# Delta rule: the fourth key projection is issued in the joins instead of in the chunks, and the projections there stand one place earlier

## What was changed

Projection 7 (the fourth head of the keys) leaves the chunks. In the joins projection 4 is now issued ahead of `join_a`, 5 between `join_a` and `join_b`, 6 between `join_b` and `far_a`, and 7 in two halves where 6 had been. In the chunks 8 to 11 stand one place earlier, and the last place (between Y and U of chunk 2) is empty. The taps, convolutions and the order of the PSUM banks follow; the silu activations keep their places in the chunks.

```diff
-    JOINED = 7
-    AFTER_Y = (None, 8, 10, None)
-    AFTER_S = (7, 9, 11, None)
+    JOINED = 8
+    AFTER_Y = (None, 9, None, None)
+    AFTER_S = (8, 10, 11, None)
...
                 last.then_inc(r_joined, 1)
+                if more:
+                    tap(5, grp + 1)
                 act.wait_ge(diag_ready, grp + 2)
                 act.wait_ge(pairs_ready, SMALL * (grp + 1))
                 for j in range(NEARS):
                     last = nc.scalar.activation(Aqk[near(j), :, near(j)], Aqc[near(j), :, :], ACT.Copy)
                 last.then_inc(aqk_spread, 1)
                 if more:
-                    tap(5, grp + 1)
                     silu(4, grp + 1)
+                    tap(6, grp + 1)
...
                 if more:
-                    tap(6, grp + 1)
                     silu(5, grp + 1)
+                    tap(7, grp + 1)
...
                     if more and AFTER_Y[c] is not None:
-                        if c == 1:
-                            act.wait_ge(q_last, grp + 1)
                         tap(AFTER_Y[c], grp + 1)
...
                     if more:
+                        if c == 0:
+                            act.wait_ge(q_last, grp + 1)
                         if AFTER_S[c] is not None:
                             tap(AFTER_S[c], grp + 1)
...
-                join_a()
                 if more:
                     pe.wait_ge(k_loaded, 16 * (grp + 2))
                     project(4, grp + 1)
+                join_a()
+                if more:
+                    project(5, grp + 1)
                 join_b()
                 if more:
-                    project(5, grp + 1)
+                    project(6, grp + 1)
                 far_a(0)
                 far_a(1)
                 if more:
-                    project_part(6, grp + 1, 0)
+                    project_part(7, grp + 1, 0)
                 far_b(0)
                 far_b(1)
                 if more:
-                    project_part(6, grp + 1, 1)
+                    project_part(7, grp + 1, 1)
...
                 spread_r()
                 if more:
                     conv(4, grp + 1)
+                    conv(5, grp + 1)
                 for h in range(2):
                     dve.wait_ge(*YU.full(("far", grp, h)))
...
                 if more:
-                    conv(5, grp + 1)
+                    conv(6, grp + 1)
...
-                            conv((None, 7, 9, 11)[c], grp + 1)
+                            conv((None, 8, 10, 11)[c], grp + 1)
...
-                    if more and c < TPB - 1:
-                        conv((6, 8, 10)[c], grp + 1)
+                    if more and c < 2:
+                        conv((7, 9)[c], grp + 1)
```

## The computation

```python
# hidden_states (4, 512, 256), H = 16 heads, DK = DV = 128
q = short_conv(x @ Wq, conv_q)      # 4 taps along the tokens, then silu
k = short_conv(x @ Wk, conv_k)
v = short_conv(x @ Wv, conv_v)
q = l2norm(q) * SCALE
k = l2norm(k)
g_eff = -exp(A_log) * softplus(x @ Wf1 @ Wf2 + dt_bias)   # a decay for each key channel
beta = sigmoid(x @ Wb)
def step(S, inp):                   # over the 512 tokens
    S = S * exp(gt)[..., None]
    err = einsum('bhk,bhkv->bhv', kt, S)
    delta = bt[..., None] * (vt - err)
    S = S + kt[..., None] * delta[:, :, None, :]
    ot = einsum('bhk,bhkv->bhv', qt, S)
y = o * silu(x @ Wg + bg)
y = y * rsqrt(mean(y * y) + EPS) * norm_w
x = x + y @ Wo
```

## The kernel as it stood

| | |
|---|---|
| median of 3 runs | 995.39 us |
| profiled execution: time | 989.37 us |
| profiled execution: span of its slowest core (core 5) | 987.3 us |
| spans of the 8 cores | 961.9 to 987.3 us |
| mean granted TensorE clock of core 5 | 0.908 |
| busy in that span: PE, DVE, ACT, POOL | 834.8, 539.8, 445.3, 364.4 us |
| projections and other products into bankP from XT and W: L1022, x192 | 107.3 us busy |

### One profiled run, no edit

The page is one execution under the profiler, slowest core; times in us unless marked ns, Lnnn a source line. Parts: engine busy times, 40 slices in busy tenths (PEclk is TensorE's granted clock), DMA queues, the critical chain, the costliest instruction groups (busy, mean ns, idle before and its releaser), DMA issues. The chain is left out here.

```text
span 987.3 us, 22772 instructions; the slowest of 8 cores (961.9 to 987.3 us)
## 1 busy us (share of the span) xinstructions
PE 834.8 (85%) x9199; PEld 602.2 (61%) x9199; DVE 539.8 (55%) x1207; ACT 445.3 (45%) x1204; POOL 364.4 (37%) x328
## 2 busy tenths in 40 slices
PE   6567898969889688896968799559998999997998
PEld 4235666757567466674957556335565666666787
DVE  5866755679466676667614233368864333334211
ACT  4543564636556347463723322248862433333111
POOL 1549803598045962459702010466300000000122
PEclk9887888989799799999959789779998999997999
DMA  5267800088100761008190042167700044000560
GB/s 136 86 168 189 233 25 1 21 184 233 27 1 23 192 185 45 1 22 207 33 324 3 9 135 71 38 134 133 248 2 0 1 116 158 1 1 1 130 218 24
DMA packets 54599, 92.81 MB, mean 94 GB/s; under 512 B 7712, under 2 KB 24000, under 8 KB 54336
## 3 DMA queue, kind: packets, MB, share of 16 engines
q1 hardware_dynamic: 53840, 90.05, 33.8%
q0 software_dynamic: 384, 1.05, 0.3%
q10 hardware_dynamic: 272, 0.26, 0.1%
HBM read 85.42 MB, written 7.36 MB: 94 GB/s over the span
## 5 line engine op out<-in xcount | busy, mean ns | idle before, releaser
L713 POOL TENSOR_TENSOR KQ<-KT,dec 128x512 f32<-128x512 f32 x100 | 149.1, 1525 | 7.4 <-PE bankQ L1022 7.3
L1022 PE MATMUL bankP<-XT,W 128*128 128x512 f32 x192 | 107.3, 685 | 13.3 <-DVE VT L1397 7.8
L2186 POOL TENSOR_TENSOR e_sg<-e_sg,e_share 128x256 f32<-128x256 f32 x16 | 11.5, 725 | 207.0 <-DMA e_share_rem<-share 179.4
L887 ACT ACTIVATE R<-Rc 32x256 f32<-32x256 f32 x160 | 66.0, 412 | 29.8 <-DVE Rc L1564 27.8
L1022 PE MATMUL bankQ<-KQ 128*32 128x32 f32 (+2 forms) x2432 | 49.9, 214 | 29.9 <-issue 20.2
L769 POOL TENSOR_TENSOR yrs<-yms,mhalf 128x4 f32<-128x4 f32 x16 | 16.2, 1014 | 152.1 <-DVE yms L1418 152.1
L1022 PEld LDWEIGHTS bankQ<-KQ 128*32 128x32 f32 (+1 forms) x2432 | 44.2, 122 | 44.8 <-issue 31.2
L1022 PEld LDWEIGHTS bankP<-XT,W 128*128 128x128 f32 x192 | 36.4, 212 | 49.1 <-issue 28.3
L2831 ACT ACTIVATE c_s<-c_s,c_nmax 128x512 f32<-128x512 f32 x64 | 45.9, 717 | 24.1 <-DVE c_nmax L2909 24.1
L2126 PE MATMUL e_bank_up<-XT_hid,e_gu 128*128 128x256 f32 (+1 forms) x216 | 51.8, 398 | 2.1 <-DVE e_hT L2198 2.1
L2909 DVE CUSTOM_DVE_ANT_0 c_s<-c_bank_s,c_table 128x512 f32<-128x512 f32 x64 | 43.6, 685 | 9.5 <-PE c_bank_s L2743 8.0
(11 more groups left out here) (347 smaller groups left out, 2036.7 us busy)
## 6 DMA issues: line engine op xcount, KB each, us to landing
dec<-decay SPq DMA_DIRECT2D x128, 256.0 KB, 5.3
s_all<-in_L_ffn_all SPq DMA_DIRECT2D x9, 768.0 KB, 13.4
e_gu<-in_L_ffn_gate_up SPq DMA_DIRECT2D x9, 736.0 KB, 10.3
l_W<-in_L_ffn_kv_wT SPq DMA_DIRECT2D x8, 512.0 KB, 10.9
e_dn<-in_L_ffn_down SPq DMA_DIRECT2D x9, 384.0 KB, 10.0
W<-in_L_attn_Wv SPq DMA_DIRECT2D x4, 512.0 KB, 5.5
W<-in_L_attn_Wk SPq DMA_DIRECT2D x4, 512.0 KB, 7.9
W<-in_L_attn_Wq SPq DMA_DIRECT2D x4, 512.0 KB, 9.7
```

The source lines that it names most:

```text
L713: last = nc.gpsimd.tensor_tensor(out[:, v], a[:, v], b[:, v], ALU.mult)
L887: last = nc.scalar.activation(Qd[near(j), eight(h), near(j)], Rc[near(j), eight(h), :], ACT.Copy)
L1022: return nc.tensor.matmul(out, lhsT, rhs, start=first, stop=last)
```

## Forecast, written ahead of the run

TensorE was taken to set the pace where the change acts. 1.1 to 2.65 us more at each of three hand-overs (3.3 to 8 us), less about 2 us for the clock, left about +3.6 us: 999 us, range 991.5 to 1005.

## Timing with the edit

Change in run time: +0.85%.

The changed kernel takes 1001.58 us (median of 21 runs, the lowest 995.20), the kernel before 993.42 us in the same comparison (21 runs, the lowest 984.99). The ratio, which leaves out the slow executions (one die at a lower clock, or over 1.5% above the fastest), is 1.0085, with a 95% interval of 1.0062 to 1.0108: about 8.4 us slower. Its core 6 stands out: 1011.9 us, where the other seven take 972.4 to 996.2.

A forecast was written before the change was run, and what follows sets the result against it.

The forecast's parts named there:

- The other places were already filled, apart from waits of some tenths that stay: In the joins, only the place ahead of `join_a` hides a wait, 0.45 us; the other projection places gain no new waits.
- The clock term: In the joins, wide products ahead of small 32x32 ones may cut time at the lower clock: about 2 us taken off.
- The extra projection as a cost of 1.4 to 3 us: One projection more lengthens the joins by 1.4 to 3.0 us at each hand-over, after 0.45 us hidden ahead of `join_a`.
- the strongest way to the other side: Denser joins keep the higher clock: 4 us less in the first stretch, the same in the second, time about 991 us.
- The term of the chunks: In chunk 2, without the projection between Y and U, U starts some 0.35 us earlier; 1.5 us become a wait for R1.

## Afterwards

### Why the prediction was right on the outcome and wrong on its cause

The main cause: the changed kernel is 0.85% slower because the third projection that TensorE computes in each join (the joins are the steps that put the inverted blocks together) waits 0.80 us for its PSUM bank, and TensorE then runs the end of the joins and the start of the chunks at 1.2 GHz nearly everywhere (granted clock below 0.95 in 24 of 24 windows of 10 us, before in 11). With the convolution that frees the bank moved ahead, so that the wait is gone, the kernel took 0.9993 (0.9961 to 1.0025) of the time before. With the wait kept in length but filled by a product that nobody uses, it took 1.0022 (0.9991 to 1.0052). So about three quarters of the loss (0.63 of 0.85%, some 6 us of 8.4, known to within some 4 us) came back without the projection starting sooner: it is the clock and not the delay. The wait's own length is at most 3 x 0.8 = 2.4 us. A second wait, for VectorE's 64x64 operand `BY`, grew by 0.43 us in about half of the joins; moving the convolution ahead took that away as well, filling the bank wait did not.

- **The direction and the range held.** Forecast were 999 us and a range of 991.5 to 1005; measured were 1001.58 us, and 8.4 us over the kernel before instead of 3.6. That is in part luck: the loss was to come from work that nothing hides, with the clock giving some of it back, and it came from the clock.
- **"The other places were already filled, apart from waits of some tenths that stay" failed.** This took the places of the projections in the joins as free of new waits. The projections take two PSUM banks in turn, so the third one of the join needs the first one's convolution to be done. VectorE does that convolution behind a 1.7 us copy. Before the change the second projection of the join stood at that place, and its bank was that of a value projection, convolved long before. The order could be read from the code and the trace before: copy and convolution stand one behind the other there, 1.70 and 2.32 us. In the changed kernel they take 1.70 + 2.31 us, and `join_b` is done 0.80 us sooner.
- **The clock term had the wrong sign.** Taken off were 2 us, on the ground that a wide product ahead of the small ones would keep the clock up. That half is true: the early drop, 4 to 8 us after the last elimination level begins, goes from 4 or 5 of 10 joins to under 1 of 10. But with the wait come later ones: at 13 us 12 of 24 joins are at the lower level, where 6 were, and the window from 16 to 26 us is below a granted clock of 0.95 in 24 of 24 joins instead of 11. Together a join spends 9.0 us at the lower level instead of 5.6, the chunks 3.0 instead of 1.3. That is 5.1 us more at each hand-over, worth up to 2.6 us, or 7.7 us in all, where 2 us were taken off.
- **The extra projection as a cost of 1.4 to 3 us failed in sign too.** With one projection more in each join of the kernel before, and nothing else changed, the time fell to 0.9907 (0.9866 to 0.9947). In its joins the denser start gives back more at the clock than 1.9 us of work costs: they are 0.6 us shorter. This is the mechanism named as the strongest way to the other side, "the denser joins keep the higher clock". In the changed kernel the joins with the bank wait gone are 0.3 us longer than before (20.79 against 20.53 us), not 1.4 to 3. But that kernel reached 0.9993 and not 0.9907, though TensorE's products stand in the same order in its joins, so the bank wait is not all that keeps the changed kernel from this gain; what else does is open.
- **The term of the chunks held in its mechanism.** With one projection taken out of chunk 2, the product U was to start 0.35 us earlier behind VectorE's R1, for which it waits; it starts 0.34 us earlier. TensorE waits 1.22 us there, not 1.5. With the bank wait gone the chunks take 35.25 us instead of 35.96, so 0.7 us are won at each hand-over, twice the term; the other half isn't traced. In the changed kernel as it is the mean stays at 35.99, as the chunks spend 3.0 us at the lower level instead of 1.3.
- **How the joins' 3.7 us add up:** 1.9 us for the projection, less 0.45 us that it hides, 0.8 us for the wait, and 3.4 us more at half pace, worth up to 1.7 us; that makes 3.95, against 24.23 - 20.53 = 3.70 in the profiled executions. It is an estimate; it leaves out that the wait for `BY` grew and that core 6 of the changed kernel's profiled execution was unusually long (without it the mean join is 23.97 us).

That the bank wait is enough, without the new order of the other engines and without the longer wait for `BY`, is shown from the other side: the kernel before with only such a wait (1.0 us on average at each of three hand-overs, 3.0 us in all) took 1.0111 (1.0059 to 1.0163) of its time, about 11 us. Its profiled execution shows 5.7 us of that in the joins and chunks.

The Trainium skill, TensorE: Matmul & The Clock Gate, section "A second HAM failure mode: psum-queue depth-cycling", tells of a kernel with bf16 products of 512 columns that cycles through PSUM banks, where TensorE idles briefly and often between groups of products, and whose clock therefore goes to and fro between half and full rate. This case's traces agree, with fp32 products and one such wait in a join: it is one of bank reuse, 0.80 us long, and after it the granted clock of 10 us is 0.51 where it was 1.00 in the same core before.

Open is how the kernel with the extra projection comes to a full 9 us. The mean span of its cores is 4.5 us shorter in the profiled execution: 1.7 us in the three joins, 4.3 us in the two stretches between one hand-over's chunks and the next one's joins, 0.7 us elsewhere, less 2.1 us that it takes longer up to the first hand-over, where the two kernels are the same. Differences of 2 us a core so arise between profiled executions without a cause in the code, and the rest wasn't found. Open is also whether the idle time or the missing wide product lets the clock fall.

### What to carry to other kernels

Where work is moved to fill TensorE's waits, follow the buffer too: with two banks in turn the piece two places later needs this one's reader to be done, and the reader's place in its engine's order has to move along. A wait of under a microsecond between small products can cost several times its length through the clock that follows (here 3.0 us of waiting and about 11 us of time), so a price list of instructions at one clock is not enough. Fill such a wait with an unused product, and the difference in time tells how much of it is not the delay; but test an unused product elsewhere too, as here one ahead of the joins made the kernel 0.93% faster by itself. Moving one convolution ahead of a copy, with the ScalarE step that feeds the next convolution, paid back the whole loss here.

### What was not expected of the hardware

- Work that nobody uses made kernels faster twice: a whole projection ahead of small products (1.9 us, three times) gave 0.9907 of the time, and one product of 128x512 in a 0.8 us wait brought the changed kernel from 1.0085 to 1.0022.
- The price of the idle time comes late, often a second time. In the first join of core 7 TensorE idles up to 144.74 us, still runs at the full clock until about 150 us, and is at the lower level (0.51) in the 10 us that follow. Of the 23 joins with the wait, 11 are like this, with the next drop 4.5 to 6.5 us after the wait began. In the other 12 the granted clock falls within 1 us of its beginning, comes back and falls again in the window from 16 to 26 us.
- One wait of 1.0 us on average at each of three places, 3.0 us in all, cost about 11 us (5.9 to 16.2).
